# Layer 1's attention product in high and low parts with a late turning of its rows, and the last product of layer 2's second step ahead of the turning for layer 3

## What was changed

In layer 1, ScalarE copies each tile's attention weights (128 x 1408) into a ring of two slots of type fp32r, VectorE subtracts that from the original to get the low part, and TensorE makes each tile out of 33 fp32r matmuls instead of 11 float32 products. `hh` is split in the same way, with a subtraction on VectorE for each of its 11 tiles, and the banks of its product come free with that subtraction. The scaling by the gate moves from VectorE to ScalarE. The residual comes two tiles behind the mix instead of one; group 0 is normalised in ScalarE's tile 7 and turned after tile 9, group 1 is normalised behind the last sigmoid. The biased rows go to `mixed`, and GpSimd waits for their store before it splits `h`. In layer 2, step 2, the transposes of layer 3's first group move behind the last tile's product, and the additions of tiles 8, 9 and 10 on VectorE each move forward; on ScalarE the roots, copies and normalisations of the parts stand in another order.

```diff
         yflat = y[:].rearrange("p t n -> p (t n)")
         h1 = wide[:, 0:NT * D].rearrange("p (t n) -> p t n", n=D)
-        hh1 = wide[:, NT * (D + 2):NT * (2 * D + 3)].rearrange("p (t n) -> p t n", n=D + 1)
+        mixed = h1
+        hh_high = wide_parts[:, NT * (D + 2):2 * NT * (D + 2)].rearrange("p (t n) -> p t n", n=D + 2)
+        hh_low = y_parts[:].rearrange("p (t n) -> p t n", t=NT)
+        attn_ring = gT_parts[:].rearrange("p (s t n) -> p s t n", s=2, t=NT)
         w_hh, w_xb = wb2[:, :, 0:D + 4], wb2[:, :, D + 4:2 * D + 6]
         fb = wide[:, 0:NT * 2 * D].rearrange("p (t n) -> p t n", n=2 * D)
         x3 = wide[:, 0:NT * D].rearrange("p (t n) -> p t n", n=D)
         scratch = xres[:].rearrange("p t n -> p (t n)")
...
         L0_BANKS = (0, 1, 2, 3, 0, 1, 2, 3, 0, 1, 0)
         SX_BANKS = (1, 6, 2, 3, 4, 5)
+        HH_BANKS = (2, 3, 2, 3, 2, 3, 1, 2, 3, 1, 2)
         V3_BANKS = (0, 1, 2, 3, 5, 6, 0, 1, 2, 3, 5)
         PARTS = (range(0, 4), range(4, 8), range(8, NT - 1), range(NT - 1, NT))
-        ROOTS = [(1, PARTS[0]), (1, PARTS[1]), (2, PARTS[0]), (2, PARTS[1]), (1, PARTS[2]), (2, PARTS[2]), (1, PARTS[3]),
+        ROOTS = [(1, PARTS[0]), (1, PARTS[1]), (2, PARTS[0]), (2, PARTS[1]), (1, PARTS[2]), (1, PARTS[3]), (2, PARTS[2]),
                  (2, PARTS[3])]
         LAST_BANKS = (6, 5, 4, 6, 5, 4, 6, 5, 6, 5, 6)
...
                 r = rows(t)
                 pool.wait_ge(x2_ready, t + 1)
-                ch.tell(nc.gpsimd.tensor_tensor(y[0:r, t, :], xres[0:r, t, :], rowv[0:r, 2, :], ALU.add), x2_biased)
+                ch.tell(nc.gpsimd.tensor_tensor(mixed[0:r, t, :], xres[0:r, t, :], rowv[0:r, 2, :], ALU.add), x2_biased)
             pool.wait_ge(xa_made, NT)
+            pool.wait_ge(x2_out, 16 * NT)
             for t in range(NT):
                 r = rows(t)
...
                 for t in tiles:
-                    r, b = rows(t), 2 + t % 2
+                    r, b = rows(t), HH_BANKS[t]
                     if t == tiles[0]:
                         pe.wait_ge(hT_ready, 6 + 2 * (t // 4) + 2)
                     if t < 2:
                         pe.wait_ge(l0_taken, 8)
-                    else:
-                        pe.wait_ge(hh_taken, t - 1)
+                    elif t == 4:
+                        pe.wait_ge(hh_split, 3)
+                    elif t == 5:
+                        pe.wait_ge(hh_split, 4)
+                    elif t >= 7 or t < 4:
+                        pe.wait_ge(hh_split, t - 2 if t >= 7 else t - 1)
                     product(bank(b, r, D + 4), [(hT[:, c, t * P:t * P + r], w_hh[:, c, :]) for c in range(C)]
                             ).then_inc(hh_made, 1)
...
             spread_left(2)
+            pe.wait_ge(hh_split, NT - 1)
             for k in range(len(SLICES)):
                 if k == 1:
...
                 product(bank(4 + t % 4, r, D + 2), [(hT[:, c, t * P:t * P + r], w_xb[:, c, :]) for c in range(C)]
                         ).then_inc(xb_made, 1)
-            pe.wait_ge(hh_taken, NT)
+            pe.wait_ge(hh_split, NT)
             pe.wait_ge(ones_set, 1)
-            pe.wait_ge(attn_ready, NT)
             for it in range(NT):
+                r = rows(it)
                 if it >= 4:
                     pe.wait_ge(mix_ready, it - 3)
-                product(bank(it % 4, rows(it), D + 1), adj_pairs(it, hh1, lhs=probs, n=D + 1)).then_inc(xa_made, 1)
+                pe.wait_ge(attn_high_ready, it + 1)
+                for jt in range(NT):
+                    q = rows(jt)
+                    weights = attn_ring[0:q, it % 2, jt, 0:r]
+                    pe.matmul(bank(it % 4, r, D + 2), weights, hh_high[0:q, jt, :], start=(jt == 0), stop=False)
+                    pe.matmul(bank(it % 4, r, D), weights, hh_low[0:q, jt, :], start=False, stop=False)
+                pe.wait_ge(attn_low_ready, it + 1)
+                for jt in range(NT):
+                    q = rows(jt)
+                    ins = pe.matmul(bank(it % 4, r, D + 2), attn_low[0:q, jt, it * P:it * P + r], hh_high[0:q, jt, :],
+                                    start=False, stop=(jt == NT - 1))
+                ins.then_inc(xa_made, 1)
                 if it == 1:
                     pe.wait_ge(l2_in, 16 * 5)
...
                         last = product(bank(7, P, 2 * A, 2 * A * c), [(w1T[:, c, :], w2s[:])])
                     last.then_inc(w12_made, 1)
-                if it == 7:
+                if it == 9:
                     turn_rows(2, 0)
...
                     if step == 0 and t >= 1:
                         turn_xa(t - 1)
-                    if step == 1 and t == NT - 2:
-                        turn_rows(3, 0, y)
                 if step == 0:
                     turn_xa(NT - 1)
...
                 ins.then_inc(l3_made, 1)
+            turn_rows(3, 0, y)
             pe.wait_ge(hT_ready, 20)
+            layer3_rows(GROUPS[0])
             turn_rows(3, 1, y)
-            layer3_rows(GROUPS[0])
             pe.wait_ge(hT_ready, 22)
             pe.wait_ge(ax_added, NT)
...
                     r = rows(t)
                     act.wait_ge(hh_made, t + 1)
-                    ch.link(nc.scalar.copy(hh1[0:r, t, 0:D], ps[0:r, 2 + t % 2, 0:D]))
-                    ch.tell(nc.scalar.copy(gpre[0:r, t, :], ps[0:r, 2 + t % 2, D:D + 4]), hh_taken)
+                    ch.link(nc.scalar.copy(hh_high[0:r, t, 0:D], ps[0:r, HH_BANKS[t], 0:D]))
+                    ch.tell(nc.scalar.copy(gpre[0:r, t, :], ps[0:r, HH_BANKS[t], D:D + 4]), hh_taken)
             norm_rows(0, h1, xres, ACT.Relu, h_ready)
...
-                r = rows(t)
...
-                ch.tell(nc.scalar.activation(probs[0:r, t, :], probs[0:r, t, :], ACT.Exp, scale=-1.0), exp1_ready)
+                ch.tell(nc.scalar.activation(probs[:, t, :], probs[:, t, :], ACT.Exp, scale=-1.0), exp1_ready)
+            def attn_high(it):
+                r = rows(it)
+                if it == 0:
+                    act.wait_ge(attn_ready, NT)
+                if it >= 2:
+                    act.wait_ge(xa_made, it - 1)
+                ch.tell(nc.scalar.copy(attn_ring[:, it % 2, :, 0:r], probs[:, :, it * P:it * P + r]), attn_high_ready)
             for k, (s, n) in enumerate(SLICES):
+                if k == 2:
+                    attn_high(0)
                 for c in range(C):
                     act.wait_ge(sums_made, 2 * k + c + 1)
                     ch.tell(nc.scalar.copy(hT[:, c, s:s + n], ps[:, (0, 4, 6)[k] + c, 0:n]), sums_taken)
+            attn_high(1)
             act.wait_ge(gates_pre, 1)
             ch.tell(nc.scalar.activation(gates[:], gates[:], ACT.Sigmoid), gates_ready)
-            for g, group in enumerate(GROUPS):
-                for t in group:
-                    r = rows(t)
-                    act.wait_ge(mix_ready, t + 1)
-                    ch.tell(nc.scalar.activation(y[0:r, t, :], y[0:r, t, :], ACT.Sigmoid), sig_ready)
-                norm_rows(g, h, xres, ACT.Relu, h_ready)
+            act.wait_ge(gates_ready, 1)
+            def gate(t):
+                r = rows(t)
+                ch.tell(nc.scalar.activation(mixed[0:r, t, :], mixed[0:r, t, :], ACT.Copy, scale=gates[0:r, t, 1:2]), gated)
+            def squash(t):
+                r = rows(t)
+                act.wait_ge(mix_ready, t + 1)
+                ch.tell(nc.scalar.activation(mixed[0:r, t, :], mixed[0:r, t, :], ACT.Sigmoid), sig_ready)
+            gate(0)
+            gate(1)
+            for t in range(NT):
+                if t + 2 < NT:
+                    attn_high(t + 2)
+                    gate(t + 2)
+                if t in (5, 9):
+                    norm_root(t // 4 - 1)
+                if t >= 1:
+                    squash(t - 1)
+                if t == 7:
+                    norm_apply(0, h, xres, ACT.Relu, h_ready)
+            squash(NT - 1)
+            norm_apply(1, h, xres, ACT.Relu, h_ready)
+            norm_rows(2, h, xres, ACT.Relu, h_ready)
...
             for t in range(1, NT):
                 turned_weights(1, t)
+                if t == 8:
+                    centre(PARTS[0])
                 split_adj(t - 1)
                 if t == 7:
                     root_of(PARTS[0])
-                if t == 8:
-                    centre(PARTS[0])
                 if t == 9:
                     root_of(PARTS[1])
-                    root_of(PARTS[0])
+            root_of(PARTS[0])
             apply_to(PARTS[0])
             split_adj(NT - 1)
-            root_of(PARTS[1])
             act.wait_ge(compared, NT)
             take_turned(0)
+            root_of(PARTS[1])
             apply_to(PARTS[1])
             root_of(PARTS[2])
+            take_high(PARTS[0])
+            root_of(PARTS[3])
             root_of(PARTS[2])
             take_turned(1)
-            take_high(PARTS[0][0:2])
-            root_of(PARTS[3])
             apply_to(PARTS[2])
             root_of(PARTS[3])
             apply_to(PARTS[3])
-            take_high(PARTS[0][2:4])
             take_high(PARTS[1])
```

(73 more changed lines are left out.)

## The program it belongs to

```python
h = max(_layernorm(x), 0);  x = x + L0(h, adj)     # N = 1354 rows, 256 features, float32
h = max(_layernorm(x), 0);  x = x + L1(h, adj)
h = max(_layernorm(x), 0);  x = x + L2(h, adj)
h = max(_layernorm(x), 0);  x = x + L3(h, adj)

def L0(h, adj):   # W0 (256x256), diag
    return (h - (adj @ h) * (diag + 1)) @ W0 + b0

def L1(x, adj):
    gate_a = sigmoid(concat([adj @ x, x], 1) @ Wa.T + ba)
    gate_b = sigmoid(concat([adj @ x, x], 1) @ Wb.T + bb)
    h = x @ W_sa
    scores = (h @ a[:256])[:, None] + (h @ a[256:])[None, :]
    e = where(adj != 0, exp(-leaky_relu(scores, 0.01)), 0)
    attn = e / (sum(e, axis=1, keepdims=True) + 1e-05)
    x_a = attn @ h
    x_b = adj @ (x @ W_gcnb) + b_gcnb
    return sigmoid(gate_a * x_a + gate_b * x_b)

def L2(X, S):     # two steps; Rf, Rb: S + I scaled by its row / column sums
    Xf, Xb, Xa, Z = X, X, X, 0
    for s in range(2):
        logits = (Xa @ W1) @ W2 @ (Xa @ W3).T
        A = softmax of each row of logits over its largest entries that together hold 0.9 of the mass
        Xf, Xb, Xa = Rf @ Xf, Rb @ Xb, A @ Xa
        Z = Z + Xf @ U1[s] + Xb @ U2[s] + Xa @ U3[s]
    return _layernorm(X + Z) * gamma + beta

def L3(x, adj):
    a = adj + I;  d = sum(a, 1) ** -0.5
    return relu((d[:, None] * a * d[None, :]) @ x @ W3.T + b3)
```

## The kernel as it stood

| | before |
|---|---|
| median of 3 runs | 752.81 us (752.02 to 752.9) |
| the profiled execution | 752.8 us, span 751.0 us |
| mean granted clock of TensorE | 0.964 |
| TensorE busy | 670.9 us, 89% of the span |
| VectorE busy | 544.4 us, 72% |
| ScalarE busy | 365.4 us, 49% |
| GpSimd busy | 70.2 us, 9% |
| chain that ended last | TensorE 57%, VectorE 29%, ScalarE 8% |
| layer 1's attention product, float32, 242 matmuls | 53.4 us busy |

### One profiled run, no edit

One profiled execution on the slowest core, in us unless ns is written; L12 is line 12 of the kernel. 1 busy time (PEld: TensorE's weight loads), 2 busy tenths in 40 slices (PEclk: granted clock), 3 DMA queues, 4 the chain that ended last, 5 costly groups with the idle time before them and its releaser, 6 DMA issues.

```text
span 751.0 us, 8555 instructions
## 1 busy us (share of the span) xinstructions
PE 670.9 (89%) x2864; PEld 449.5 (60%) x2864; DVE 544.4 (72%) x1317; ACT 365.4 (49%) x612; POOL 70.2 (9%) x81
## 2 busy tenths in 40 slices
PE   2999999999996798999889999999999059988797
PEld 2755764478873446997555444444443048876797
DVE  6422436953554889761789999999999899977762
ACT  4483138911333743453687988883000826566200
POOL 0300000003117000000000000000000045440000
PEclk9999999999998999999999999999999569998999
DMA  9510010001000000000000010000000020000001
GB/s 318 203 21 0 0 29 1 0 1 42 22 28 12 0 1 1 2 1 1 0 1 0 1 42 0 1 0 0 2 0 0 14 76 1 0 1 0 1 30 47
DMA packets 13980, 16.98 MB, mean 23 GB/s; under 512 B 3962, under 2 KB 12578, under 8 KB 13932
## 3 DMA queue, kind: packets, MB, share of 16 engines
q1 hardware_dynamic: 13244, 16.00, 6.4%
q10 hardware_dynamic: 688, 0.39, 0.2%
HBM read 13.62 MB, written 2.77 MB: 22 GB/s over the span
## 4 chain that ended last, share of the span: by engine, by line
PE 57%; DVE 29%; ACT 8%; issue 3%; POOL 2%; DMA 1%; DVEq 0%; ACTq 0%; POOLq 0%
PE ps L515 44%; DVE xres L1459 7%; PE ps L891 4%; PE ps L734 3%; DVE cand L1629 3%; DVE probs L1430 2%; PE ps L898 2%; PE ps L553 2%; DVE cand L1420 2%; DVE gT L1640 2%; DVE xres L1624 1%; PE ps L646 1%; ACT probs L1064 1%; ACT h L946 1%; ACT wide L1100 1%
## 5 line engine op out<-in xcount | busy, mean ns | idle before, releaser
L515 PE MATMUL ps<-wide,adjT 128*128 128x512 f32 (+3 forms) x242 | 105.7, 592 | 0.0
L515 PE MATMUL ps<-adjT,h 128*128 128x512 f32 (+3 forms) x264 | 103.1, 549 | 1.8 <-DVE probs L1430 1.8
L1459 DVE SCALAR_TENSOR_TENSOR xres<-probs,stat 128x1354 f32<-128x1354 f32 x65 | 101.4, 1624 | 0.0
L515 PEld LDWEIGHTS ps<-adjT,h 128*128 128x128 f32 (+1 forms) x264 | 50.3, 193 | 50.5 <-issue 41.7
L515 PEld LDWEIGHTS ps<-wide,adjT 128*128 128x128 f32 (+3 forms) x242 | 45.0, 186 | 58.9 <-issue 58.9
L515 PE MATMUL ps<-h,gT 128*128 128x257 f32 (+3 forms) x242 | 58.4, 399 | 1.8 <-DVE y L1854 0.9
L515 PE MATMUL ps<-wide,probs 128*128 128x257 f32 (+3 forms) x242 | 53.4, 380 | 0.0
L515 PEld LDWEIGHTS ps<-h,gT 128*128 128x128 f32 (+3 forms) x242 | 46.3, 195 | 11.3 <-issue 2.5
L1084 ACT ACTIVATE waste<-probs,stat 128x1354 bf16<-128x1354 f32 (+2 forms) x34 | 45.1, 1326 | 15.1 <-DVE stat L1455 14.2
L515 PEld LDWEIGHTS ps<-wide,probs 128*128 128x128 f32 (+3 forms) x242 | 44.6, 185 | 7.8
L515 PE MATMUL ps<-wide_parts,gT_parts 128*128 128x256 f32 (+3 forms) x242 | 44.2, 285 | 1.0 <-ACT gT_parts L1124 1.0
(11 more groups left out here) (294 smaller groups left out, 1257.9 us busy)
## 6 DMA issues: line engine op xcount, KB each, us to landing
probs<-in_adj SPq DMA_DIRECT2D x10, 677.0 KB, 14.5
wb<-in_L_gnn_U SPq DMA_DIRECT2D x6, 256.0 KB, 3.1
x_rows<-y SPq DMA_DIRECT2D x10, 128.0 KB
wide<-x_rows SPq DMA_DIRECT2D x1, 1280.0 KB
out_rows<-xres SPq DMA_DIRECT2D x10, 128.0 KB
xres<-in_x SPq DMA_DIRECT2D x2, 512.0 KB, 5.5
probs<-in_adj SPq DMA_DIRECT2D x1, 391.4 KB
wb<-in_L_gnn_weight ACTq DMA_DIRECT2D x1, 256.0 KB, 4.2
```

Of the source, the lines that this page charges most:

```text
L515: last = pe.matmul(dst, lhsT, rhs, start=(k == 0), stop=(k == len(pairs) - 1))
L1459: c.lag(V.scalar_tensor_tensor(dumps[t % 2], probs[:, t, :], limit[:, t:t + 1], probs[:, t, :], ALU.is_ge, ALU.mult, accum_out=S["mass"][: ...
```

## Expected

TensorE was taken to bound layer 1's attention, and ScalarE's and VectorE's queues the end of layer 2. The terms summed as 752.8 - 10.4 + 1.3 + 4.5 - 3.5 = 744.7 us, range 741 to 749.

## Measured

New time over old: 0.9898, so faster.

The changed kernel takes 745.71 us, median of 4 runs (744.24 to 746.26), against 752.86 us (752.02 to 753.53) of the kernel before beside it: ratio 0.9898, 95% interval 0.9883 to 0.9912, which is 7 us less. The profiled execution has a span of 743.4 us (751.0 before) and a mean granted clock of 0.967 (0.964).

A forecast was written before the change was run, and what follows sets the result against it.

The forecast's parts named there:

- the product of the attention: Layer 1's attention: 33 fp32r matmuls take 3.90 us per tile, 0.95 us less, 10.4 us less over 11 tiles.
- the end of layer 2: Layer 2's last product ahead of the transposes: layer 3's product starts about 3.5 us before 703.22 us.
- the two losses: In layer 1, time given back: about 1.3 us in the first stage and 4.5 us behind the last attention tile.
- the first stage: Layer 1's start: subtractions of hh stand in VectorE's queue ahead of work TensorE waits for, about 1.3 us more.
- the tail: Behind layer 1's last attention tile: residuals, sigmoids and group 1's normalisation come later, TensorE idles about 7 us; 4.5 us longer.
- VectorE stands level with TensorE, but two tiles ahead: Layer 1's attention: VectorE, at about 3.9 us per tile with its new subtraction, prepares ahead, so the pace should hold.
- The strongest way to a loss: VectorE paces layer 1's attention at 4.85 us per tile; total 755 us; chance of a slower kernel 0.05.
- near 692: End of layer 2: the last tile's normalisation comes near 692 us instead of 694.66 us.
- with fewer copies behind it: End of layer 2: fewer copies after the last normalisation help layer 3's product start about 3.5 us before 703.22 us.

## Looking back

### Why the prediction was right in direction and size, and which terms missed

The forecast was 744.7 us, range 741 to 749; measured were 745.71 us. It was a sum of four terms, and each is told here with what the traces and runs showed. That the sum came within 1.0 us is in part luck: the product of the attention and the end of layer 2 each brought 1.1 us less than forecast, and the two losses came out 1.5 us smaller in the changed kernel's trace. Three of the four terms, the first stage, the tail and the end of layer 2, were put down without a working for their last step.

**The attention product in 33 fp32r matmuls per tile: forecast 10.4 us less, 9.3 us in the trace.** This is the main cause of the gain. TensorE was busy without a gap in this stage, at 4.85 us per tile in float32; it now needs 3.93 us. The stretch from the first product of the other branch to the last mix fell from 65.24 to 55.90 us, although VectorE got a subtraction of 1.65 us per tile and ScalarE a copy of 1.37 us. The forecast took 3.90 us per tile from layer 2's product of the same form, which held to 0.03 us for the second tile; others started up to 4.12 us apart (169.26 to 173.38 us), and TensorE once waited 0.6 us for VectorE's copy of the turned `w1`. With layer 1's half alone the kernel measured 748.34 us, ratio 0.9941, 4.4 us less than before, where the forecast had a net of 4.5 to 4.6 us.

**VectorE stands level with TensorE, but two tiles ahead: the pace held.** The strongest way to a loss, that VectorE would hold the loop at the old pace, didn't come. How near it was shows when 10 of the 11 low products of each tile were left out, about 13 us of matmuls (110 of 0.12 us): the stretch from the first attention matmul to the last mix shrank by 0.4 us only. From the sixth mix to the last, VectorE waited for ScalarE for 1.0 us and for TensorE never, in the changed kernel and in that one alike, and took 20.19 and 20.11 us. So in the second half of the loop both engines were full: going below 3.9 us per tile needs less work on VectorE first.

**The first stage: forecast 1.3 us more, 0.6 us in the trace.** The subtractions of `hh` do stand ahead of work that TensorE needs, but VectorE stood idle ahead of each of the eleven, 0.42 us long, until ScalarE's copy was there (11.7 us in all), and TensorE waited for them once, 0.36 us. This term was sized too high: the stretch from the first product of `hh` to the first of the other branch is 66.94 us in all four kernels that split `hh` and 66.32 us in both that don't. Another 0.45 us of delay was there before any of the new work began, and belongs to no term; that point lay anywhere from 91.95 to 93.54 us in the six traces.

**The tail behind the last tile: forecast 4.5 us more, 3.7 us in this pair of traces, up to 6.0 us in others.** The mechanism was right: TensorE idled 7.79 us until group 1 was normalised (about 7 us forecast), behind a root, two table loads of 1.28 us and three sigmoids. From the last mix on, the idle time was 3.8 us longer than the 3.91 us before, the transposes of group 1 added 1.7 us, and the two projections gave 1.8 us back, since they took 8.07 us together where they had taken 3.60 and 6.43 us. But the projections' time isn't fixed. With layer 1's half alone, and so with the same tail, they took 9.18 us behind a wait of 7.81 us, and the tail was 25.69 us instead of 24.56; with the old tail and the new end of layer 2 the second projection took 5.22 us instead of 6.43, and the tail was 19.67 us instead of 20.85. In each pair what differs is how long TensorE's granted clock stayed at 0.50, its lower level: in the new tail until about 227 us or 228 us, in the old one its mean over the second projection was 0.56 or 0.69. The tail thus became 3.7 to 6.0 us longer, depending on the pair, and 4.5 us lies inside; the traces don't show that this term was missed.

The tail is also the price of something. With sigmoids, residuals, normalisations and the turning of group 0 back in their early places and the fp32r products kept, the kernel measured 751.32 us, ratio 0.9974: its tail was 6.8 us shorter than the changed kernel's, but its loop was 12.7 us longer. ScalarE waited for a group's statistics with the next tile's high part still to copy, TensorE stood 4.68 and 4.19 us, and its granted clock was 0.63 just behind the first stall. So the late turning loses in the tail and wins more in the loop, and without it hardly any of the gain was left: the new end of layer 2, which was still in, has a ratio of 0.9962 alone.

The Trainium skill, in "ScalarE: Activation LUTs", section "What ACT_TABLE_LOAD costs", puts a table load at about 1283 ns and a switch with its drain at about 2.66 us. The trace agrees with the first, 1.28 us, and not with the second: a load at 199.39 us, 0.02 us behind the root before it, was followed by its sigmoid at 200.68 us, so a switch cost 1.3 us in these queues.

**The end of layer 2: forecast 3.5 us less, 2.4 us measured.** This step missed. With this half alone the kernel measured 750.43 us, ratio 0.9962, and its trace has 96.24 us from GpSimd's first product of kept weights to layer 3's first product, against 98.66 us before. The part about the queues held: counted from the same GpSimd product, the last tile's normalisation came 87.66 us later (691.35 - 603.69) where it had been 90.10 us (694.66 - 604.56), 2.4 us earlier, close to the 2.7 us that the forecast had in its "near 692". What failed was "with fewer copies behind it": from the normalisation to layer 3's product it was 8.58 us (691.35 to 699.93) against 8.56 us before. Before, six copies of 3.01 us together stood on ScalarE ahead of the copy of the last turned rows. There are fewer now, but ScalarE's copy of the second turned group now stands behind a root that waits for VectorE, TensorE idles 4.45 us for it, and the 16 matmuls behind that wait take 5.62 us at a granted clock of 0.64, where the 16 of the first group, in the same trace, took 3.72 us at 1.00. The last rows lie ready from 691.95 us and are turned at 694.28 us, behind those matmuls. So what fewer copies gave went into this new wait and the slow matmuls behind it, as far as the trace tells; no run changed this order alone.

The Trainium skill, in "TensorE: Matmul & The Clock Gate", section "Architectural detail: the array is 16× 32×32, not 1× 128×128", says that ScalarE and VectorE work their queues strictly in order. The trace of the changed kernel agrees at this place: the turned rows of the second group stood in PSUM from about 680.6 us (the transposes at 679.50 us took 1.09 us), and ScalarE took them at 683.91 us, behind four copies and two roots.

**Do the halves add up?** The ratios of the two halves run alone, 0.9941 and 0.9962, multiply to 0.9903; the whole has 0.9898, interval 0.9883 to 0.9912. The terms of this pair of traces, 9.3 - 0.6 - 3.7 + 2.3, give 7.3 us of the 7.6 us by which the span fell. What stays open is the small rest: 0.45 us lost before the first new operation, and 0.66 us gained between layer 2's first block maximum and step 2's products, where the change alters nothing. That stretch varies from kernel to kernel (359.8 us before, 359.1 after, 358.6 to 359.2 in the four others), so no cause is claimed for it.

### What to carry to other kernels

When one engine is full and a cheaper form of its product asks the others for a copy and a subtraction per tile, add up the work of those engines per tile first, and then look in their queues for anything that waits on the tile just finished: sigmoids and two normalisations right behind their tiles cost 12.7 us in the loop here, and their later places cost 6.8 us in the tail. Time a stage by where its last result leaves it; an engine freed early gains nothing when the next copy stands in its queue behind something that waits for a third engine. A wait put between two products cost more than its length here, since the matmuls behind it ran at the lower clock; and how long they did so varied by over 1 us from trace to trace with the same code, so a stage behind a long wait is judged by several traces.

### What was not expected of the hardware

Taking matmuls away from a full loop left its length unchanged: with 10 of 33 gone per tile VectorE's queue took the same 20.1 us from the sixth mix to the last, and TensorE's granted clock was 1.00 from 170 to 184 us and 0.79 from 184 to 216 us, so its remaining matmuls spread over the time that was freed. Waits of 3.35 to 4.68 us were followed by a mean granted clock of 0.54 to 0.72 over the next 4 to 6 us, one of 2.78 us (in the tail with the early turning) by 1.00 over the next 3.6 us. The 7.79 us wait in the changed kernel's tail was followed by a clock of 0.50 from 223 to 227 us, through all eight transposes and into the projections, and the 7.81 us wait of the same code in another trace by 0.50 until about 228 us: 1.1 us more for the same two projections.
